# A graph network on one core: x loaded first, h split by groups of tiles, shorter comparisons, target offsets on ScalarE

### What does this kernel compute?

```python
h = jnp.maximum(_layernorm(x, axis=-1), 0.0)
# layer 0
msg = h[src] + edge_attr_64
agg_mean = segment_sum(msg, dst, N) / jnp.maximum(segment_sum(ones, dst, N), 1.0)[:, None]
z = relu(_batchnorm(((1.0 + eps[0]) * h + agg_mean) @ W1 + b1, gamma1, beta1))
x = x + relu(_batchnorm(z @ W2 + b2, gamma2, beta2))
# layer 1
h = jnp.maximum(_layernorm(x, axis=-1), 0.0)
# dinv = 1/sqrt(out-degree); propagate(t) = segment_sum(-dinv[src] * dinv[dst] * t[dst], src, N)
residual = h
for W, b in ((W1, b1), (W2, b2), (W3, b3)):        # Tx2 = 2 * propagate(Tx1) - Tx0, K = 6
    h = relu(sum(Tx_k @ W[k] for k in range(6)) + b)
x = x + h + residual
```

### Which lines change?

x is loaded first, on SyncE's queue. The reduction of its variance comes at the fourth of five steps of the digits, the square root on ScalarE before the last copy. In the counts stage the two parts of h are made by groups of four tiles (seven groups), on ScalarE after each group of counts of tile 0 and the first two of tile 1, on VectorE through tile 1, and TensorE waits for each group of h in turn. The comparisons write 125 values per block instead of 128. The offsets of the targets move from one VectorE instruction per tile to four ScalarE activations, done one tile ahead.

```diff
@@ sync / scalar queues, keys stage
+            sp.dma_start(tiles3(b.xa[:, :], D), A.x.rearrange("(i p) c -> p i c", p=T)).then_inc(x_in, 16)
             sp.wait_ge(key_made, 1)
...
-            act.dma_start(tiles3(b.xa[:, :], D), A.x.rearrange("(i p) c -> p i c", p=T)).then_inc(x_in, 16)
...
-            layernorm_root(nc, act, s, b, b.sta, var_a, std_a)
             for j in range(NB):
+                if j == NB - 1:
+                    layernorm_root(nc, act, s, b, b.sta, var_a, std_a)
                 act.wait_ge(turned, j + 1)
                 copy_digits(nc.scalar, j)
@@ vector, keys stage
-            nc.vector.tensor_scalar(b.tfirst[:, :], steps[:, 0:G, 0], float(T), None, ALU.mult)
...
-                nc.vector.memset(b.goff[:, FAT[j]:FAT[j] + n], float(FB * j))
+                nc.vector.tensor_scalar(tiles3(b.nfirst[:, :], len(FC))[:, :, j], steps[:, 0:G, 0], -float(T), -float(FB * j),
+                                        ALU.mult, ALU.add)
...
-                if j == 1:
+                if j == NB - 2:
                     dve.wait_ge(squared, G)
                     nc.vector.tensor_reduce(var, tiles3(b.sqa[:, :], D), AX.X, ALU.add).then_inc(var_a, 1)
-                if j == NB - 2:
-                    count(0, NB - 1, 0)
+            count(0, NB - 1, 0)
             count(NB - 1, NB, 1)
@@ h in parts
-def upper_parts(nc, s, b, act, hw):
+def upper_parts(nc, s, b, act, hw, n):
-    act.wait_ge(hw.h_made, s.G)
-    nc.scalar.activation(tiles3(b.hs[:, :], s.HW)[:, :, 0:s.D], tiles3(b.xca[:, :], s.D), ACT.Copy,
+    k0, kn = s.chunks[n]
+    relu_tiles(nc, s, b, act, hw, range(k0, k0 + kn))
+    act.wait_ge(hw.h_made, k0 + kn)
+    nc.scalar.activation(tiles3(b.hs[:, :], s.HW)[:, k0:k0 + kn, 0:s.D], tiles3(b.xca[:, :], s.D)[:, k0:k0 + kn], ACT.Copy,
                          scale=HSCALE).then_inc(hw.upper_made, 1)
...
-def lower_parts(nc, s, b, dve, hw):
+def lower_parts(nc, s, b, dve, hw, n):
+    k0, kn = s.chunks[n]
+    dve.wait_ge(hw.upper_made, n + 1)
+    hs3 = tiles3(b.hs[:, :], s.HW)[:, k0:k0 + kn]
...
@@ sorted_counts, gpsimd
-        pool.wait_ge(hw.lower_made, 1)
+        pool.wait_ge(hw.lower_made, s.NCH)
         pool.wait_ge(hw.h_stored, 16)
...
-            pool.wait_ge(q.rel_made, i + 1)
+            pool.wait_ge(q.rel_made, i - 1)
             load_targets(pool, s, b, A, i, odd, q)
@@ sorted_counts, vector
-            nc_to = to[:, 0:blocks * 2 * P * 2].rearrange("p (w t r h) -> p w t r h", h=2, r=P, t=2)
+            nc_to = to[:, 0:blocks * 2 * T * 2].rearrange("p (w t r h) -> p w t r h", h=2, r=T, t=2)
...
-        def targets(i, odd, pair):
-
-            dve.wait_ge(dk_in[odd], 16 * NF * (pair + 1))
-            nc.vector.scalar_tensor_tensor(b.rel[:, :], dk[odd][:, :], b.tfirst[:, ds(i, 1)], b.goff[:, :],
-                                           ALU.subtract, ALU.subtract).then_inc(q.rel_made, 1)
...
-                dve.wait_ge(q.rel_made, i + 3)
+                dve.wait_ge(q.rel_made, i + 1)
...
-                if g == 0 and not joins and odd:
-                    lower_parts(nc, s, b, dve, hw)
-                if g == 0:
-                    targets(i, odd, pair)
+                if not joins and odd:
+                    for n in chunks_at(g, s.NCH):
+                        lower_parts(nc, s, b, dve, hw, n)
@@ sorted_counts, tensor
                 for n in chunks_at(g, s.NCH):
+                    if odd:
+                        pe.wait_ge(hw.lower_made, n + 1)
                     sum_and_turn(nc, s, b, pe, j, n, q)
...
-        pe.wait_ge(hw.lower_made, 1)
@@ sorted_counts, scalar
+        def targets(i, odd, pair):
+
+            act.wait_ge(dk_in[odd], 16 * NF * (pair + 1))
+            for j, n in enumerate(FC):
+                cols = slice(FAT[j], FAT[j] + n)
+                last = nc.scalar.activation(b.rel[:, cols], dk[odd][:, cols], ACT.Identity,
+                                            bias=b.nfirst[:, ds(i * NF + j, 1)])
+            last.then_inc(q.rel_made, 1)
+
+        def next_targets(i, odd, pair):
+
+            act.wait_ge(q.hots_made, 2 * i)
+            targets(i, odd, pair)
...
             for g in range(NG):
                 move_group(j + 1, 1 - odd, g)
+                if isinstance(j, int) and j == 0 and NG + g < s.NCH:
+                    upper_parts(nc, s, b, act, hw, NG + g)
                 for n in chunks_at(g, s.NCH):
                     store_turned(nc, s, b, act, j, n, q)
                 if g == 1:
                     stage_features(nc, s, b, act, j, odd, q, joined)
+                if g == 3 and more:
+                    next_targets(j + 2, odd, pair + 1)
...
         start_counts(act, q)
+        targets(0, 0, 0)
         for g in range(NG):
             move_group(0, 0, g)
-            relu_tiles(nc, s, b, act, hw, chunks_at(g, G))
-        upper_parts(nc, s, b, act, hw)
+            if g == 3:
+                next_targets(1, 1, 0)
+            upper_parts(nc, s, b, act, hw, g)
```

More of the change, by code:

```diff
@@ L128, in place @@
         ("digits", P, 2 * G * HALF * WT, F16),
-        ("iotas", P, 2 * P * 2, F16), ("goff", P, FN, F32), ("tfirst", P, G, F32),
+        ("iotas", P, 2 * P * 2, F16), ("nfirst", P, G * len(FC), F32),
         ("dk0", P, FN, I32), ("dk1", P, FN, I32), ("rel", P, FN, F32), ("hs", T, G * s.HW, F16)])
@@ L132, in place @@
     c_at = run(digits, top, [
-        ("hot0", P, 2 * P * n0, F16), ("hot1", P, 2 * P * n0, F16),
+        ("hot0", P, 2 * T * n0 + 2 * (P - T), F16), ("hot1", P, 2 * T * n0 + 2 * (P - T), F16),
         ("oe", P, FN * FB, F32),
@@ L137, in place @@
     c_at = (c_at + 63) // 64 * 64
-    run(digits, digits + 4 * T * n0 * 2, [
+    run(digits, digits + 8 * T * n0, [
         ("osrc", P, G * T, F16), ("geni", P, 2, I32), ("gen", P, 4, F32), ("genr", P, G, F32),
@@ L465, in relu_tiles @@
                              scale=b.sta[:, 3 * s.G + i:3 * s.G + i + 1]).then_inc(hw.h_made, 1)
-def upper_parts(nc, s, b, act, hw):
-    act.wait_ge(hw.h_made, s.G)
-    nc.scalar.activation(tiles3(b.hs[:, :], s.HW)[:, :, 0:s.D], tiles3(b.xca[:, :], s.D), ACT.Copy,
-                         scale=HSCALE).then_inc(hw.upper_made, 1)
-def lower_parts(nc, s, b, dve, hw):
[L477 to L480, removed]
+def upper_parts(nc, s, b, act, hw, n):
[3 more added lines that the diff above has]
+    nc.scalar.activation(tiles3(b.hs[:, :], s.HW)[:, k0:k0 + kn, 0:s.D], tiles3(b.xca[:, :], s.D)[:, k0:k0 + kn], ACT.Copy,
+                         scale=HSCALE).then_inc(hw.upper_made, 1)
+def lower_parts(nc, s, b, dve, hw, n):
+    k0, kn = s.chunks[n]
+    dve.wait_ge(hw.upper_made, n + 1)
+    hs3 = tiles3(b.hs[:, :], s.HW)[:, k0:k0 + kn]
+    nc.vector.scalar_tensor_tensor(hs3[:, :, s.D:2 * s.D], tiles3(b.xca[:, :], s.D)[:, k0:k0 + kn], HSCALE, hs3[:, :, 0:s.D],
+                                   ALU.mult, ALU.subtract).then_inc(hw.lower_made, 1)
 def store_h(s, b, sp, hw):
@@ L682, in vector @@
     def vector(dve):
-        both_iotas = tiles3(b.iotas[:, :], 2).rearrange("p (t r) h -> p t r h", t=2)
+        both_iotas = tiles3(b.iotas[:, :], 2).rearrange("p (t r) h -> p t r h", t=2)[:, :, 0:T, :]
         def compare(to, at, blocks):
-            nc_to = to[:, 0:blocks * 2 * P * 2].rearrange("p (w t r h) -> p w t r h", h=2, r=P, t=2)
+            nc_to = to[:, 0:blocks * 2 * T * 2].rearrange("p (w t r h) -> p w t r h", h=2, r=T, t=2)
             digit = b.digits[:, ds(at, blocks * 2 * HALF)].rearrange("p (w t h) -> p w t h", h=HALF, t=2)
-            return nc.vector.tensor_tensor(nc_to, digit.unsqueeze(3).broadcast_to([P, blocks, 2, P, HALF]),
-                                           both_iotas.unsqueeze(1).broadcast_to([P, blocks, 2, P, HALF]), ALU.is_equal)
+            return nc.vector.tensor_tensor(nc_to, digit.unsqueeze(3).broadcast_to([P, blocks, 2, T, HALF]),
+                                           both_iotas.unsqueeze(1).broadcast_to([P, blocks, 2, T, HALF]), ALU.is_equal)
         def group(i, odd, g):
@@ L712, in hots, with tile @@
                                     ALU.is_equal).then_inc(q.hots_made, 1)
-        def tile(i, odd, pair, joins=True):
+        def tile(i, odd, joins=True):
             for g in range(NG):
                 group(i, odd, g)
-                if g == 0 and not joins and odd:
-                    lower_parts(nc, s, b, dve, hw)
-                if g == 0:
-                    targets(i, odd, pair)
+                if not joins and odd:
+                    for n in chunks_at(g, s.NCH):
+                        lower_parts(nc, s, b, dve, hw, n)
                 if g in (1, 2):
@@ L728, in tile @@
                     mean_of(nc, s, b, dve, i - 2, odd, q, b.agg if isinstance(i, int) else b.early)
-        dve.sem_inc(q.rel_made, 2)
         dve.sem_inc(q.sums_joined, 1)
-        tile(0, 0, 0, False)
-        tile(1, 1, 0, False)
+        for t in hot:
+            nc.vector.memset(t[:, 4 * T * GW:], 0.0)
+        tile(0, 0, False)
+        tile(1, 1, False)
```

(37 more changed lines are left out.)

### What does the profiler show before the change?

One profiled execution on the slowest core, in us unless ns is written; L12 is line 12 of the kernel. 1 busy time (PEld: TensorE's weight loads), 2 busy tenths in 40 slices (PEclk: granted clock), 3 DMA queues, 4 the chain that ended last, 5 costly groups with the idle time before them and its releaser, 6 DMA issues.

```text
span 947.7 us, 24324 instructions
## 1 busy us (share of the span) xinstructions
PE 848.4 (90%) x8837; PEld 534.8 (56%) x8837; DVE 683.1 (72%) x1624; ACT 307.9 (32%) x715; POOL 72.1 (8%) x139
## 2 busy tenths in 40 slices
PE   2367888888887889999999999999999999999997
PEld 1157777777777465455455554554555545555554
DVE  7859999999994476667667766666667666676664
ACT  1565767677675633111111122111101211111111
POOL 2212212122210200000000000000000000000000
PEclk9988999999999567999999999999999999999999
DMA  4443545454451300000000000000000000000001
GB/s 115 128 119 122 169 127 169 137 157 152 141 167 40 64 1 3 0 2 1 1 1 1 1 1 1 1 1 1 1 1 1 1 1 1 1 1 1 1 6 29
DMA packets 29861, 44.25 MB, mean 47 GB/s; under 512 B 15875, under 2 KB 16031, under 8 KB 29798
## 3 DMA queue, kind: packets, MB, share of 16 engines
q1 hardware_dynamic: 22200, 39.88, 13.3%
q0 software_dynamic: 4224, 1.90, 1.5%
q10 hardware_dynamic: 3374, 1.63, 0.7%
HBM read 41.26 MB, written 2.12 MB: 46 GB/s over the span
## 4 chain that ended last, share of the span: by engine, by line
PE 60%; DVE 1%; ACT 1%; issue 1%
PE ps L1338 52%; PE ps L1321 4%; PE ps L1356 3%; PE ps L1024 1%; DVE sum L1534 1%; ACT other L1457 0%; ACT hN L1444 0%; ACT bB L1444 0%; DVE ua L1594 0%; DVE ua L1572 0%; DVE hc L1597 0%; ACT hTp L1432 0%
## 5 line engine op out<-in xcount | busy, mean ns | idle before, releaser
L1338 PE MATMUL ps<-C,vs 125*128 125x500 f16 (+1 forms) x2625 | 515.8, 352 | 0.0
L1338 PEld LDWEIGHTS ps<-C,vs 125*128 125x128 f16 x2625 | 240.0, 98 | 239.1 <-issue 1.6
L1457 ACT ACTIVATE other<-ps 64x250 f32<-64x250 f32 (+1 forms) x195 | 71.4, 366 | 428.5 <-PE ps L1338 427.4
L688 DVE TENSOR_TENSOR hot<-digits,iotas 128x2560 f16<-128x2560 f16 x125 | 185.0, 1482 | 8.8 <-PE ps L757 7.1
L1534 DVE TENSOR_TENSOR sum<-ps,other 64x250 f32<-64x250 f32 (+1 forms) x195 | 78.9, 405 | 124.7 <-ACT other L1457 122.8
L757 PE MATMUL ps<-hot 128*128 128x125 f16 x1250 | 98.5, 225 | 36.6 <-DVE hot L688 29.4
L808 ACT ACTIVATE C<-ps 125x625 f32 (+1 forms) x125 | 89.9, 719 | 66.4 <-PE ps L757 65.0
L757 PEld LDWEIGHTS ps<-hot 128*128 128x128 f16 x1250 | 78.8, 100 | 49.2 <-issue 24.5
L536 ACT ACTIVATE C<-ps 125x500 f32 (+3 forms) x175 | 88.7, 540 | 16.6 <-PE ps L516 16.2
L510 PE MATMUL ps<-hs,C 125*128 125x129 f16 x625 | 71.3, 225 | 15.3 <-ACT stageh L543 15.3
L1572 DVE TENSOR_TENSOR ua<-ps,gv 125x256 f32<-125x256 f32 (+1 forms) x105 | 41.2, 392 | 36.5 <-PE ps L1356 36.1
(11 more groups left out here) (188 smaller groups left out, 618.7 us busy)
## 6 DMA issues: line engine op xcount, KB each, us to landing
fx<-in_edge_attr_dram SPq DMA_DIRECT2D x50, 352.0 KB, 3.6
fx<-in_edge_attr_dram SPq DMA_DIRECT2D x25, 384.0 KB, 3.8
fx<-in_edge_attr_dram SPq DMA_DIRECT2D x25, 320.0 KB, 3.6
dk<-in_dst_dram POOLq DMA_DIRECT2D x50, 5.5 KB, 3.3
xa<-in_x_dram ACTq DMA_DIRECT2D x1, 781.2 KB
h_dram<-xca SPq DMA_DIRECT2D x1, 781.2 KB
hin<-h_dram SPq DMA_DIRECT2D x1, 781.2 KB
hc<-in_x_dram SPq DMA_DIRECT2D x1, 781.2 KB
```

What stands on the lines that cost most here:

```text
L688: return nc.vector.tensor_tensor(nc_to, digit.unsqueeze(3).broadcast_to([P, blocks, 2, P, HALF]), both_iotas.unsqueeze(1).broadcast_to([P, ...
L1338: last = nc.tensor.matmul(ps[:, at:at + kn * T], source[:, k * 2 * D:(k + 1) * 2 * D], b.C[:, k * s.NP + k0 * T:k * s.NP + (k0 + kn) * T], ...
L1457: last = nc.scalar.activation(other[n % 2][to_row:to_row + D, 0:w], ps[row:row + D, at + k * T:at + k * T + w], ACT.Copy)
```

### How fast was the old version?

| | |
|---|---|
| time, median of 3 runs | 950.46 us (949.54 to 950.63) |
| profiled execution: its own time, its span | 949.4 us, 947.7 us |
| keys stage | 0 to about 39 us |
| counts stage | about 39 to 300 us |
| busy over the span: PE, DVE, ACT, POOL | 848.4, 683.1, 307.9, 72.1 us |
| DVE waits for the squares of x (L443) | 2.3 us |
| DVE waits for x (L410) | 2.2 us |

### Faster or slower?

The kernel now needs 0.51% more time.

The changed kernel takes 955.73 us (median of 5 runs, 954.84 to 955.97), the kernel before 950.63 us (5 runs, 949.54 to 950.77): 1.0051 times the time before, 95% interval 1.004 to 1.0063. It is slower by 5.1 us, outside the range that was given. The profiled execution took 955.97 us, its span is 954.5 us, 6.8 us more than before.

What follows compares the result with a forecast made beforehand. The prediction took VectorE, busy 57.86 of 60 us, to set the pace of the counts stage. From 950.5 us it took 8 for 22 tiles and added 3.5 for the start: 946 us, 939 to 953 in 8 of 10 cases.

Steps and rivals of the forecast that it cites:

- The gain of a steady tile: Counts stage: offsets off VectorE (0.255 us) and five shorter comparisons (0.16 in all) gain 0.36 us a tile, 8 in 22.
- The keys stage: Before the counts: x earlier removes VectorE's 2.3 us wait for the squares but shares transfers with dst and src; gain 1 us.
- The start of the counts stage: First tiles: VectorE's 6.20 us wait goes, but h's store goes out some 5 us later, delaying tile 2's targets; 4.5 us lost.
- the whole start: Keys stage and first tiles of the counts stage together: put at 3.5 us lost.
- The strongest way to the other side: ScalarE's wait for tile 2 grows to 8 us above the old wait, gain per tile halves: 950.5 - 4 + 7 gives 953.5.

### Why was the prediction wrong?

The forecast was 946 us, faster; the changed kernel took 955.7 us against 950.6. The main cause of the loss is the start, in two steps that each cost more than the 1.3 us that 21 steady tiles gave back. x, issued on a queue of its own beside dst, held back dst and moved the first comparison from 39.43 to 42.55 us. The split of h by groups put the store of h 4.4 us further back against the first comparison, and behind it the targets of tile 2, and tiles 0 to 2 took 4.6 us longer. With x last on ScalarE's queue again the changed kernel took 952.11 us; with the targets of tiles 2 and 3 loaded ahead of the wait for that store it took 944.74 us.

- **The gain of a steady tile (forecast 0.36 us a tile, 8 us in 22 tiles) is the step that failed most.** It was read from VectorE's busy share, 57.86 of 60 us, as if whatever comes off VectorE came off the tile. Measured: 1.3 us in 21 tiles, 0.06 a tile. The pace is a loop through two engines: three of the five comparisons, two one-hots, then TensorE's features and one group. In the kernel before, a steady tile takes 9.75 us. The offsets (0.255 us) and the other two comparisons ran beside TensorE's part, and taking them off only made VectorE's wait there longer: 4.9 us before and 9.0 us after, between 100 and 250 us, over 16 waits each. What is left is three times 0.028 us, 0.08 a tile. One more instruction of 0.25 us at the place of the offsets left the kernel before at 949.66 us against 949.17; the same instruction behind the second comparison, with the one-hot waiting for its signal, made it 957.9.

- **The keys stage (forecast a gain of 1 us) lost 3.1 us.** The forecast named the sharing of the transfers but sized it too small. What counts is which load is needed first: dst heads the whole chain of the keys (dst, key, table, gather, digits), and x is needed only behind it. In the kernel before, VectorE took up dst at 6.26 us without a wait; with x issued at 0.90 us on another queue, beside dst at 0.89, it waited 3.69 us, until 9.95. VectorE's 2.3 us wait for the squares of x did go, but it stayed away with x back in its old place too: the later reduction is enough for that, without the earlier x. The Trainium skill, "DMA: Bandwidth & Descriptors", section "Queues, rings and completion order", says that a transfer engine takes turns between the queues that have work for it. The trace agrees: another queue gave x no way of its own. In the first 10 us that queue moved 0.40 MB and the queue of dst and src 0.79, together 1.19 MB, where before the one queue with all three moved 1.11 MB, and VectorE had dst 3.7 us later; x last on dst's queue brought the first comparison back to 38.84 us.

- **The start of the counts stage (forecast 4.5 us lost, the 3.5 us of the whole start with the 1 us of the keys put back) was right in its path and in size:** 4.6 us. The wait of VectorE for h, 6.20 us, went, and the store of h went out 19.3 us behind the first comparison instead of 15.0, 4.4 us later where some 5 were forecast; GpSimd loads the targets of tile 2 only behind that store. The wait for them grew from 5.4 us on VectorE to 13.5 us on ScalarE. With h in one piece and all else as changed, the store went out at 57.66 instead of 61.89 us and the kernel took 952.65 us, with a wait of 6.5 us for h back in it: that wait was not what held the stage. The forecast gave the later store to the casts and the offsets on ScalarE together. It is the making of h in groups: with h in one piece and the offsets still on ScalarE the store is back at 15.0 us behind the first comparison, with h in groups and the offsets on VectorE again it stays at 18.9. The kernel with the offsets on VectorE again took 954.01 us, 1.7 below the changed one, with intervals that overlap.

- **The strongest way to the other side (953.5 us: the wait 8 us longer, the gain halved) had the right direction, in part by luck.** ScalarE's wait did come out 8.1 us longer than the old one (13.52 against 5.38), but the stage lost 4.6 us by it, not 8; with the 3.1 us lost in the keys stage, where a gain of 1 us was forecast, the start still comes to 7.7, near the 7 put for it. The gain of the steady tiles, put at 4 us, was 1.3.

What isn't settled: the undone parts bring back 3.6, 3.1 and 1.7 us, together more than the 5.1 us lost. If they add up, something gains; by the traces that is the three shorter comparisons of each loop and the later reduction of the squares (with x put back the first comparison comes at 38.84, 0.6 us ahead of the kernel before). The comparisons alone weren't run. The single profiled span differs by 6.8 us where the medians differ by 5.1, so a part read from two traces may be off by more than 1 us. Loading the targets of tiles 2 and 3 ahead wasn't run in the kernel before, which waits 5.38 us for the first of them.

### What carries over to other kernels?

An engine that is busy 96% of a stage need not set its pace: follow one period from an instruction to the same one in the next tile, across the engines, and count only what lies on that loop; the instructions just ahead of a small wait that ends each period (here 0.30 us) lie outside it. Doubling a cheap instruction at two places tells the two kinds apart at once; neither copy should make a neighbour wait for its signal, or that wait is measured with it. Before a wait is taken away, look for what else hangs on the end of the work behind it: h was ready for TensorE sooner by parts, but the store, the clearing of the pads and the next targets all hung on its last part; loading those targets ahead of that wait was worth 11.0 us here. And a load that isn't needed first shouldn't be issued beside the one that is, even on another queue: here that cost 3.6 us.

### What did the runs show of the hardware that was not expected?

- 781 KB of x on a second queue, issued 0.01 us after 384 KB of dst, made VectorE wait 3.69 us for dst, where without it VectorE found dst there.
- From the issue of the store of h to GpSimd's next instruction took 9.1 to 9.2 us in five kernels (before 54.41 to 63.56, changed 61.89 to 71.13, x put back 58.16 to 67.34, h in one piece 57.66 to 66.83, targets early 62.05 to 71.19), whenever it went out; it is 781 KB.
- An extra instruction of 0.26 us between the second comparison and the one-hot that waits for its signal moved that one-hot from 1.41 us to 1.79 us behind the start of the comparison, 0.38 us, more than its own length (timeline of that kernel, 170 to 182 us):

```profile
172.00 1.49 DVE L688 TENSOR_TENSOR hot<-digits,iotas 128x2560 f16<-128x2560 f16 x1 [0.31 <-PE ps L764]
...
173.41 0.26 DVE L706 SCALAR_TENSOR_TENSOR rel<-dk,tfirst,goff 128x44 f32<-128x44 int32 x1
...
173.79 0.89 DVE L715 TENSOR_TENSOR oe<-rel,iotas 128x704 f32<-128x704 f32 x1
```
